# Rounding the expert weights by DRAM-to-DRAM copies during attention, in place of stores from layer one's ring

## The diff under test

Layer one is called with `keep` off: it stores nothing, and its loads wait for no store. The copies to `wbf` are now 88 plain DMAs from DRAM to DRAM that cast, one for each expert and group (3.1 MB of float32 read, 1.6 MB of bf16 written). GpSimd issues them in its own order: 16 after the loads of the output weights in the norm before attention, 8 after the weights of each of heads 2 to 7, two times 8 at later points of the last heads, and the last 8. Layer two's GpSimd waits for all 88 after its scatter is issued and before its first load of weights.

```diff
+        s_rnd = sem("s_rnd")
+
+        def round_weights(e, lo, hi):
+            for i in range(lo, hi):
+                x, g = divmod(i, NGRP)
+                e.dma_start(wbf.ap()[x, g], wexp.ap()[x, g]).then_inc(s_rnd, 16)
...
                     e.wait_ge(s_lg, QT)
+                    if wsrc is wbf:
+                        e.wait_ge(s_rnd, 16 * E * NGRP)
...
                         e.dma_start(wo_sb[:, h * D:(h + 1) * D], wo.ap()[h]).then_inc(s_wo, 16)
+                    round_weights(e, 0, 16)
                 blk.gpsimd(na_gpsimd)
...
                     for h in range(2, H):
                         e.wait_ge(s_qk, 8 * (h - 1))
                         qk_weights(e, h)
+                        round_weights(e, 8 * h, 8 * h + 8)
+                    for h in range(2):
+                        e.wait_ge(s_qk, 8 * (H - 1) + 3 + 5 * h)
+                        round_weights(e, 8 * (H + h), 8 * (H + h) + 8)
+                    round_weights(e, 80, E * NGRP)
                 blk.gpsimd(at_gpsimd)
...
-        ffn_sublayer(1, xin, wexp, 3, K_B1, 2, True)
+        ffn_sublayer(1, xin, wexp, 3, K_B1, 2, False)
```

## What the kernel has to compute

```python
x = x + 0.5 * ffn(layernorm(x))      # layer one
x = x + attention(layernorm(x))      # 8 heads of 128, causal, with a rank-one term per head
x = x + 0.5 * ffn(layernorm(x))      # layer two: the same weights as layer one

def ffn(x):                          # 8 experts, 2 per token, hidden size 2816
    normed = rmsnorm(x)
    topk_w, topk_idx = top_k(softmax(normed @ router.T), 2)   # weights made to sum to 1
    for e in range(8):
        gate, up = split(normed @ gate_up[e].T)
        out_e = (silu(gate) * up) @ down[e].T
        moe += combine[..., e] * out_e
    return x + clip(alpha) * moe
```

## The kernel as it stood

| | |
|---|---|
| median of 3 runs | 4619.6 us (4583.86 to 4734.16) |
| profiled execution | 4589.83 us, span 4588.3 us |
| cores' spans | 4411.5 to 4588.3 us |
| TensorE matmul busy | 3340.2 us (73%) |
| GpSimd busy | 1641.9 us (36%) |
| q0, GpSimd's DMA queue | 474.57 MB, 40.3% of 16 engines |
| layer one's first and last matmuls | 276.8 us, about 2310 us |
| layer two's | about 3245 us, 4478.8 us |

### Profiler output for the unedited kernel

How to read it: one execution, slowest core, us unless ns; L and a number is a source line. 1 busy time by engine, 2 the same in 40 slices (tenths; PEclk the granted TensorE clock), 3 DMA queues, 4 the chain that set the end, 5 groups by cost and what they waited for, 6 DMA issues and landing times. The chain is left out here.

```text
span 4588.3 us, 58653 instructions; the slowest of 8 cores (4411.5 to 4588.3 us)
## 1 busy us (share of the span) xinstructions
PE 3340.2 (73%) x17648; PEld 1663.8 (36%) x17648; DVE 1326.7 (29%) x3315; ACT 932.2 (20%) x1899; POOL 1641.9 (36%) x1637
## 2 busy tenths in 40 slices
PE   2525867677956868588847777754699999999990
PEld 2412323333422334233413333334344444444440
DVE  2401212111211212122245777433122222222223
ACT  1200111111101111111124666422111111111110
POOL 1254545545354455456321000012433333333332
PEclk9987988898978989789979999865799999999995
DMA  5287498891989856800074000242545423543208
GB/s 177 91 190 204 75 252 170 209 276 38 199 191 261 157 184 132 212 17 22 10 229 134 10 10 6 70 147 104 212 177 177 175 94 112 175 179 114 88 22 297
DMA packets 282905, 642.60 MB, mean 140 GB/s; under 512 B 161264, under 2 KB 161520, under 8 KB 260080
## 3 DMA queue, kind: packets, MB, share of 16 engines
q0 software_dynamic: 226448, 474.57, 40.3%
q1 hardware_dynamic: 56160, 164.28, 10.1%
HBM read 1586.65 MB, written 513.28 MB: 458 GB/s over the span
## 5 line engine op out<-in xcount | busy, mean ns | idle before, releaser
L636 PE MATMUL pGU<-ring,xT 128*128 128x512 bf16 x7480 | 1834.4, 390 | 281.1 <-DMA ring<-wexp,widx 196.9
L636 PEld LDWEIGHTS pGU<-ring,xT 128*128 128x128 bf16 x7480 | 742.5, 100 | 1207.0 <-issue 393.8
L657 PE MATMUL pO<-ring,hidT 128*128 128x512 bf16 x3740 | 992.9, 389 | 0.0
L357 POOL DMA_INDIRECT ring<-wexp,widx x759 | 752.0, 991 | 655.9 <-PE pO L657 333.0
L561 DVE COPY hidT<-pHT 128x256 bf16<-128x256 bf16 x935 | 272.9, 292 | 2377.0 <-PE pHT L645 1796.6
L408 ACT ACTIVATE sg<-pGU 128x256 f32<-128x256 f32 x935 | 357.6, 384 | 2710.3 <-PE pGU L636 2206.3
L357 POOL DMA_INDIRECT ring<-wbf,widx x429 | 424.2, 989 | 800.2 <-PE pO L657 790.1
L645 PE MATMUL pHT<-idb_sb,hid 128*128 128x128 bf16 x1870 | 261.8, 223 | 308.2 <-DVE hid L566 259.2
L566 DVE TENSOR_TENSOR hid<-sg,pGU 128x256 bf16<-128x256 f32 x935 | 393.1, 420 | 273.2 <-ACT sg L408 168.5
L657 PEld LDWEIGHTS pO<-ring,hidT 128*128 128x128 bf16 x3740 | 333.3, 100 | 233.9 <-issue 22.2
L645 PEld LDWEIGHTS pHT<-idb_sb,hid 128*128 128x128 bf16 x1870 | 181.4, 99 | 547.9 <-issue 343.1
(11 more groups left out here) (151 smaller groups left out, 2038.2 us busy)
## 6 DMA issues: line engine op xcount, KB each, us to landing
yexp<-ot SPq DMA_DIRECT2D x85, 512.0 KB
xg<-xsort SPq DMA_DIRECT2D x85, 256.0 KB
xres<-ring SPq DMA_DIRECT2D x32, 512.0 KB, 2.9
ring<-wexp,widx POOLq DMA_INDIRECT x759
xsort<-zero SPq DMA_DIRECT2D x46, 256.0 KB, 4.2
ring<-xin SPq DMA_DIRECT2D x16, 512.0 KB, 4.0
xb_a<-xres SPq DMA_DIRECT2D x16, 512.0 KB
x<-xb_a SPq DMA_DIRECT2D x16, 512.0 KB
```

Of the source, the lines that this page charges most:

```text
L357: e.indirect_dma_start(ring0[:, lo:lo + CW], None, wrows, bass.IndirectOffsetOnAxis(widx[:, j:j + 1], axis=0), bounds_check=bound, oob_is_ ...
L636: ins = e.matmul(pGU[m % 2][:], xT[s % NX][:, k * 128:(k + 1) * 128], weights(g, k), start=(k == 0), stop=(k == DC - 1))
L657: ins = e.matmul(pO[s2 % 2][:, n * 512:(n + 1) * 512], hidT[i % 3][:, c * 128:(c + 1) * 128], weights(g2, GE // 512 + 2 * c + n), start=(g ...
```

## Timing with the edit

New time over old: 1.0607, so slower.

The changed kernel takes 4974.06 us in the median of 4 runs (4861.16 to 5055.61), against 4676.88 us before on the same chip (4583.86 to 4797.48). The ratio is 1.0607 with a 95% interval of 1.035 to 1.0863: about 6% slower. Some executions are slowed on one half of the cores whatever the kernel: the ratio leaves them out, the two medians don't, and since the profile of before was slowed on cores 4 to 7, the stages are compared on core 0, whose span was 4459.3 us before and 4840.9 us after.

A forecast was written before the change was run, and what follows sets the result against it. The prediction took layer one, where the change acts, to be held up by DMA, not TensorE. From 4620 us it took 450 off for layer one and added 220 for layer two's late start: 4390 us, range 4170 to 4680.

The forecast's parts named there:

- Layer one would give 450 us without its stores: Layer one: without stores and their waits, 8 times 43 us and half to two thirds of unit waits, 450 us off.
- The copies would take 986 us, within 775 to 1166 us: Between the layers: 138 MB at 179 GB/s take 775 us; 415 MB read and written, 986 at 421 GB/s, 1166 at 356.
- My slowest case: Copies between the layers: reads and writes together, 415 MB, held to 356 GB/s, take 1166 us.
- Layer two would start soon after the copies have landed: Layer two's start: about 790 us available for copies, so 0 to 400 us late, likeliest 220; queued queries' weights hidden in that wait.
- The way to the other side: DRAM-to-DRAM copies at half the load's rate, 1550 us; layer two 760 us late, ending at 4930 us; slower by over 2%: 0.16.

## Looking back

### Why the prediction was wrong

**The main cause.** The forecast was 4390 us, 5% faster; the kernel became 6% slower. The 88 copies, 138 MB written, need the DMA engines for 1250 us, and each stage between the two layers waits for some transfer that stands behind them or beside them. On core 0 the copies were issued from 1880 us on and were done near 3215 us, at a mean DMA share of 1.00 and 113 GB/s from 1950 to 3200 us, and only then did the last 275 us of the stretch begin. With the copies left out, the stretch between layer one's last and layer two's first matmul took 968 us in place of 1743 us. The 432 us that layer one gave were lost almost twice over.

**Layer one would give 450 us without its stores: right, on core 0 it gave 432 us (1895 to 1463 us).** The waits for the ring, 438.5 us before, are 24.8 us after, and the matmuls, at a granted clock of 0.98 in place of 0.89, are busy for 1397 us in place of 1455. The trace read for the forecast came from core 7, where the waits for the ring were only 195 us, and 190 us more were short waits of another kind. On cores 0 to 3 those were at most 1.0 us. On core 7 they are gone after the change and its layer one gave 573 us (2031 to 1458 us), but no run tells the change from what else slowed cores 4 to 7 in that execution.

**The copies would take 986 us, within 775 to 1166 us: this failed first.** They took 138.4 MB / 111 GB/s = 1247 us. The forecast's middle value held read and written bytes together to the 421 GB/s of a load of bf16 rows. But that is what one core drew at its best, and all eight copy at the same time. The right ceiling was in the same trace: float32 loads landed 179 GB/s, which is 358 GB/s read. When copies with no cast read half as much and wrote as much, they wrote 163 to 169 GB/s; read and written together, both kinds make about 330 GB/s a core. My slowest case, 356 GB/s for both sides, was the nearest, and still 7% too fast (1166 us for 1247).

That loads share a rate between two neighbouring cores shows in layer one after the change. From 600 to 630 us cores 2 and 3 both load:

```profile
core 2: us, PE busy (x) PEld busy (x) DVE busy (x) ACT busy (x) POOL busy (x), PEclk, DMA share, GB/s
600.00:630.00 30.00, 30.00 (x169) 14.76 (x168) 7.56 (x21) 5.65 (x12) 15.87 (x16) 1.00 1.04 179
```

```profile
core 3: us, PE busy (x) PEld busy (x) DVE busy (x) ACT busy (x) POOL busy (x), PEclk, DMA share, GB/s
600.00:630.00 30.00, 30.00 (x169) 14.71 (x167) 8.80 (x24) 6.83 (x15) 15.72 (x16) 1.00 1.04 179
```

and from 750 to 765 us core 0 loads while core 1 moves 72 GB/s:

```profile
750.00:765.00 15.00, 14.95 (x78) 7.10 (x77) 5.35 (x13) 3.08 (x7) 8.49 (x9) 1.00 1.06 246
```

From 735 to 780 us, with its neighbour at 1 to 72 GB/s, core 0 landed 213 to 246 GB/s, where two together land 179 each. It isn't the number of loading cores: in the same 30 us as cores 2 and 3, cores 4 and 7 landed 215 and 218 GB/s, with their neighbours 5 and 6 at 19 and 11. That the copies share in the same way is inferred from this, as no run had one core copy alone. The Trainium skill, HBM Reference, section Specifications, gives about 716 GB/s for the memory that two cores share, 358 GB/s for each; by that rule the copies have 415 MB / 358 GB/s = 1160 us as an estimate. The loads of this trace agree with it (179 GB/s landed in bf16 are 358 GB/s read by each core), and the copies, which read and write, stay some 8% below it (about 330 GB/s a core).

**Layer two would start soon after the copies have landed, its norm and routing and the heads' waits for weights hidden beneath them: this failed, and cost nearly as much again.** I looked at the wait that the change writes down, the one for all 88 copies, and that wait was free: 0.30 us between the last scatter and the first load. Three others took its place. A block ended only when GpSimd's DMAs had landed, so attention began 211 us after its norm. The heads' weights are cast by GpSimd's queue, behind eight copies of 14 us each (257 us). And the output projection's 512 KB tiles share the engines with the copies' long pieces (355 us in 13 waits). The last nearly went away when the copies were cut into 4 KB pieces (13 us a tile for 68), but then the block's end held layer two's norm from 3045 to 3226 us. When the blocks ended without waiting as well, attention waited 457 us for its weights in place of 253. With both edits the kernel was still at a ratio of 1.0491 to the one before, since the copies' bytes remained. In the changed kernel 275 us came after the last copy, 238 of them layer two's norm, routing and scatter, where the forecast had left room for little but the scatter.

The sum in the forecast's own terms, on core 0: the stretch between layer one's last and layer two's first matmul took 941 us before and should have taken 941 + 220 = 1161 us, of which 133 us up to the first copy, 986 us of copies and 42 us behind them. It was 1743 = 133 + 1335 + 275 us. So the copies' own 1247 us for 986 are 261 us of the error of 582 us, and what came behind them is 233 us. The last 88 us, by which 1335 exceeds 1247 us, I put down to the stretch's other transfers, which take their turns; no run separates them. The three waits of 211, 257 and 355 us lie in the same time and are not to be added.

**The way to the other side was right in kind, not in size.** I named copies at half the load's rate as the way to lose, with 1550 us and 4930 us, and gave a slower kernel 0.16. They ran at 111 for 179 GB/s, 0.62 of it, and took 1247 us. That the profiled execution's 4861 us still came near 4930 us is luck: waits that I hadn't thought of made up the rest.

### What to carry to other kernels

An idle DMA queue is not free room. Before work is moved there, divide a core's bytes, read and written together, by the rate that a core reaches when its neighbour works too (here 358 GB/s for loads, about 330 for copies), and compare the time with the length of the idle stretch. Then list every other transfer in the stretch, however small, and ask which queue it stands in and what the end of each block waits for; a small load behind long copies waits for them. The wait that the program spells out may be the one that costs nothing.

### What the runs showed of the hardware

- Copies from DRAM to DRAM, with all cores copying, ran at the same sum of both sides: 108 to 111 GB/s written with a cast from float32 to bf16 (twice as much read), 163 to 169 GB/s written without a cast (as much read), about 330 GB/s a core in both cases, at a DMA share of 1.00.
- Loads cast from float32 landed 179 GB/s on each of two neighbouring cores, and 213 to 246 GB/s on a core whose neighbour moved 1 to 72.
- The cast copy's rate didn't depend on its pieces: about 110 GB/s with the long ones, with 12 KB and with 4 KB written in a piece. But another queue's 512 KB tiles came at 68 us each beside the long pieces, at 13 us beside 4 KB. The Trainium skill, DMA: Bandwidth & Descriptors, section Queues, rings and completion order, says that an engine takes turns between its queues by packets; the two rates agree with that, and how long a packet was no run shows directly.
- With a block's end that waits for GpSimd's DMAs, attention began at 2135 us, without at 1947 us; with copies in 4 KB pieces at 2124 and 1927 us.
- GpSimd issued an indirect DMA each 1.29 us, even where the indices move nothing. With 33 of them, 43 us, for a slot of 30 us of matmuls, layer two took 2018 us in place of 1350 us; by estimate 400 of the 668 us are this, and the rest I put down to the loads of float32 rows, which no run separates.
